# A graph layer whose attention branch moves from the node stage into an unrolled edge loop

## What was changed

The node stage makes only y: POOL normalises a tile, PE transposes it and multiplies it by the weights of y, ACT and DVE take turns to evacuate. The transposed tiles `xT` are kept. The edge loop is unrolled in all engines, its waits use constants, and all source indices are loaded ahead. Turns 0 to 24 of it also make q, k and v of one tile each, with the softmax of q every fifth turn; turns 25 to 32 make the softmax of k, the context and `mix_w`; turns 33 to 50 make the attention output, its norm, and its addition to the residual. In the combine stage s is added by matmuls on `xT` to the accumulation of the `wz` sums, and the attention's output and norm are gone. There are fewer matmuls that only keep PE busy there, and 14 in place of 4 ahead of the node stage. The diff is cut to its core:

```diff
--- before.py
+++ after.py
...
+                nc.gpsimd.tensor_scalar(xn[:, t % 8, :], resid[:, t, :], mv_x[:, t, 0:1], n_rstd[:, t:t + 1],
+                                        ALU.subtract, ALU.mult).then_inc(S["xn_ready"], 1)
...
-            def gather(k):
+            for j in range(8):
+                pool.wait_ge(y_stored[j], 16 * len(range(j, NT, 8)))
+            pool.wait_ge(S["edges_in"], 64)
+
+            for g in range(EG):
+                if g >= 4:
+                    pool.wait_ge(S["prod_ready"], g - 3)
                 for j in range(GT):
-                    pool.indirect_dma_start(xg[:, k, j, :], None, y_dram[:], bass.IndirectOffsetOnAxis(
-                        ap=idx_sb[:, k, j:j + 1], axis=0)).then_inc(rows_in[k], 16)
-
...
+            def qkv_evacuated(t):
+                act.wait_ge(S["qkv_ps"], t + 1)
+                A.activation(qs[:, t // TB % 2, t % TB, :], ps[:, 6, 0:HD], ACT.Identity, scale=n_inv[:, t:t + 1])
+                A.activation(kv[:, t, 0:2 * HD], ps[:, 6, HD:3 * HD], ACT.Identity, scale=n_inv[:, t:t + 1]).then_inc(S["qkv_sb"], 1)
...
+            for i in range(EDGE_TURNS):
...
+                evacuate(4 * i + 1)
+                silu(2 * i + 3)
+                if i < NT:
+                    qkv_evacuated(i)
...
+                evacuate(4 * i + 2)
+                evacuate(4 * i + 3)
...
+            def om_summed(first, end):
+                dve.wait_ge(S["om_sb"], end)
+                dve.wait_ge(S["resid_ready"], NT)
+                for t in range(first, end):
+                    last = V.scalar_tensor_tensor(om[:, t, :], om[:, t, :], ocol[:, 2, t:t + 1], gout_b[:], ALU.mult, ALU.mult)
+                link(last)
+                V.tensor_tensor(resid[:, first:end, :], resid[:, first:end, :], om[:, first:end, :], ALU.add).then_inc(S["om_added"], 1)
...
+            def sum_rows(i):
...
+                for j in range(TB):
+                    t = i * TB + j
+                    dve.wait_ge(S["gnn_ps"], t + 1)
+                    if t == 0:
+                        dve.wait_ge(S["om_added"], 13)
+                    V.scalar_tensor_tensor(resid[:, t, :], ps[:, j, 0:D], node_a_sb[:, t:t + 1], resid[:, t, :],
+                                           ALU.mult, ALU.add).then_inc(S["x_summed"], 1)
+                dve.wait_ge(S["x_summed"], (i + 1) * TB)
+                for j in range(TB):
+                    last = V.bn_stats(cstat[:, j, :], resid[:, i * TB + j, :])
+                link(last)
...
+            keep_busy(14, 7)
...
+            def projection(t):
+                pe.wait_ge(S["xT_sb"], t + 1)
...
+                for k in range(2):
+                    last = T.matmul(ps[:, bank, k * P:(k + 1) * P], xT[:, t, k, :], wys[:, k, 0, :], start=True, stop=True, skip_group_check=True)
+                last.then_inc(S["y_ps"], 1)
+
+            pe.wait_ge(S["wy_scaled"], 1)
+            transposes(0)
+            for t in range(1, NT):
+                transposes(t)
+                projection(t - 1)
+            projection(NT - 1)
...
-            with pe.Fori(0, EDGE_TURNS) as i:
-                weights(1, i * 2 + 1, None)
-                sums(i, 0)
-                hidden(0, i * 32 + 64, i * 2 + 1)
-                weights(2, i * 2 + 2, i * 4 + 1)
-                sums(i, 1)
-                weights(3, i * 2 + 2, i * 4 + 2)
-                hidden(1, i * 32 + 64, i * 2 + 2)
-                sums(i, 2)
-                weights(0, i * 2 + 3, i * 4 + 3)
-                sums(i, 3)
+            def qkv(t):
+                if t == 0:
+                    pe.wait_ge(S["cols_ready"], 1)
+                else:
+                    pe.wait_ge(S["qkv_sb"], t)
+                for k in range(2):
+                    last = T.matmul(ps[:, 6, 0:3 * HD], xT[:, t, k, :], wqkv[:, k, :], start=(k == 0), stop=(k == 1))
...
+            def attention(t):
+                pe.wait_ge(S["mixw_sb"], 1)
+                if t >= 2:
+                    pe.wait_ge(S["om_sb"], t - 1)
+                T.matmul(ps[:, 6 + t % 2, 0:D], zT[:, 4, t * P:(t + 1) * P], mix_w[:], start=True, stop=True).then_inc(S["om_ps"], 1)
+
+            def background_1(i):
+                if i < NT:
+                    qkv(i)
+                if i >= 7 and (i - 7) % TB == 0 and (i - 7) // TB < NODE_TURNS:
+                    q_transposes((i - 7) // TB, 0, 4)
+                if i == NT:
+                    k_maxima()
+                if i == NT + 1:
+                    k_bound()
+                if i == K0 + 1:
+                    context((0, 1), False)
+                if i == K0 + 2:
+                    context((2, 3), False)
+                if i == K0 + 3:
+                    context((4,), True)
+                if i == K0 + 4:
+                    context_turned()
+                if i == K0 + 5:
+                    mixing()
+                if OM0 <= i and 2 * (i - OM0) < NT:
+                    attention(2 * (i - OM0))
...
+            hidden(0)
+            hidden(1)
+            weights(0)
+            for i in range(EDGE_TURNS):
+                weights(4 * i + 1)
+                sums(4 * i)
+                hidden(2 * i + 2)
+                weights(4 * i + 2)
+                sums(4 * i + 1)
+                background_1(i)
+                weights(4 * i + 3)
+                hidden(2 * i + 3)
+                sums(4 * i + 2)
+                background_2(i)
+                weights(4 * i + 4)
+                sums(4 * i + 3)
...
-            def lin2_and_attention(i, j):
-                pe.wait_ge(S["gnn_sb"], i * TB + (j + 1))
-                nodes = slice((i * TB + j) * P, (i * TB + j + 1) * P)
-                for b, c0 in ((3, 0), (0, 64), (1, 128), (2, 192)):
-                    T.matmul(ps[:, j, c0:c0 + MUL], zT[:, b, nodes], wz[:, b, :], start=(b == 3), stop=False, skip_group_check=True)
-                T.matmul(ps[:, j, 256:512], zT[:, 4, nodes], mix_w[:], start=False, stop=True, skip_group_check=True).then_inc(S["gnn_ps"], 1)
...
+            def node_sums(i, j):
+                t = i * TB + j
+                if t >= TB:
+                    pe.wait_ge(S["x_summed"], t - 4)
+                nodes = slice(t * P, (t + 1) * P)
+                for k in range(2):
+                    T.matmul(ps[:, j, k * P:(k + 1) * P], xT[:, t, k, :], wys[:, k, 1, :], start=(k == 0), stop=False, skip_group_check=True)
+                for b, c0 in ((3, 0), (0, 64), (1, 128), (2, 192)):
+                    last = T.matmul(ps[:, j, c0:c0 + MUL], zT[:, b, nodes], wz[:, b, :], start=False, stop=True, skip_group_check=True)
+                last.then_inc(S["gnn_ps"], 1)
...
-                    keep_busy(22 if i == 0 else 12, 5, 256)
-
+                if i == 0:
+                    keep_busy(8, 6, 256)
             places(NODE_TURNS - 1)
...
```

More of the change, by code:

```diff
@@ L72, in link @@
         ins.then_inc(self.sem, 1)
[L73 to L80, removed]
+        self.eng.wait_ge(self.sem, self.n)
 def bc(ap, axis, n):
@@ L151, in program @@
[L151 to L159, removed]
+        flag_i = sb("flag_i", [1, 2], I32)
@@ L168, in program @@
[L168 to L175, removed]
@@ new lines, in program @@
+        h_f = sb("h_f", [P, 2, CHUNK])
+        h_flat = h_f[:].rearrange("p s c -> p (s c)")
+        sel = sb("sel", [P, 2, 4, 4, WIN])
+        hot = sb("hot", [P, TPT, WIN])
+        stage = sb("stage", [P, 2, 4, WIN])
+        dst_i = zq[:, 0:ET].bitcast(I32)
+        inw = zq[:, ET:2 * ET]
+        first_f = zq[0:1, 2 * ET:2 * ET + EG]
+        o = 2 * ET + EG
+        fc1_sb = zq[0:32, o:o + P]
+        fc1_hl = zq[0:32, o + P:o + 3 * P].rearrange("p (a c) -> p a c", a=2)
+        fc2_sb = zq[:, o + 3 * P:o + 5 * P]
@@ L265, in _ @@
+            sp.dma_start(first_i[:], dst_first).then_inc(S["edges_in"], 16)
             sp.dma_start(ea_sb[:], ea).then_inc(S["edges_in"], 16)
[L266 to L274, removed]
-                    sp.dma_start(y_v[:, bass.ds(i * TB + j, 1), :].rearrange("p a c -> p (a c)"), ysb[:, j, :]).then_inc(y_stored[j], 16)
@@ L291, in _ @@
-            sp.wait_ge(S["h_ready"], 2 * EDGE_TURNS - 1)
-            load_scalars(0, 2 * EDGE_TURNS * CHUNK, CHUNK)
-            sp.wait_ge(S["h_ready"], 2 * EDGE_TURNS)
-            load_scalars(1, (2 * EDGE_TURNS + 1) * CHUNK, CHUNK)
+            for t in range(NT):
+                if t % 2 == 0:
+                    sp.wait_ge(S["y_act"], t // 2 + 1)
+                else:
+                    sp.wait_ge(S["y_dve"], t // 2 + 1)
+                sp.dma_start(y_v[:, t, :], ysb[:, t % 8, :]).then_inc(y_stored[t % 8], 16)
@@ new lines, in _ @@
+            sp.wait_ge(S["prepared"], 1)
+            sp.wait_ge(S["es_stored"], 32)
+            for n in range(2):
+                load_scalars(n, n * CHUNK, CHUNK)
+            sp.dma_start(buf_dram[0:30 * P, :].rearrange("(p a) d -> p a d", p=P), bc(zero_row, 1, 30)).then_inc(S["zero_in"], 16)
```

(246 more changed lines are left out.)

904 lines of the change are left out of this document (372 added, 532 removed).

## What the kernel has to compute

```python
xn = _layernorm(x)
# graph convolution
s  = lin(xn, sc) * a                      # per node
y  = lin(xn, lin1) * a                    # per node
w  = silu(edge_scalars @ fc_w1) @ fc_w2   # per edge
mids = products(w, y[edge_src], edge_attr)
agg  = segment_sum(mids, edge_dst)        # edges sorted by dst
gnn  = c_s * s + c_x * lin(agg, lin2) * a
# linear attention over all nodes
q, k, v = split(rmsnorm(xn, g_pre) @ w_qkv, 3)
q = softmax(q, features) * SCALE
k = softmax(k, nodes)                     # plus 4 memory keys
context = k @ v
mix = rmsnorm((context @ q) @ w_out + b_out, g_out) + xn
x = x + gnn + mix
# experts: argmax of a gate, at most C rows for each expert
x = x + moe(_layernorm(x))
```

## Where the time went without the edit

| what | value |
|---|---|
| median of 3 runs | 1050.19 us (1050.07 to 1051.69) |
| profiled execution | 1048.92 us |
| its span | 1046.8 us, granted clock 0.942 |
| PE busy | 946.3 us (90%) |
| DVE busy | 730.9 us (70%) |
| POOL busy | 532.5 us (51%) |
| ACT busy | 371.9 us (36%) |

### Its profile

How to read it: one execution, slowest core, us unless ns; L and a number is a source line. 1 busy time by engine, 2 the same in 40 slices (tenths; PEclk the granted TensorE clock), 3 DMA queues, 4 the chain that set the end, 5 groups by cost and what they waited for, 6 DMA issues and landing times. The chain is left out here.

```text
span 1046.8 us, 22611 instructions
## 1 busy us (share of the span) xinstructions
PE 946.3 (90%) x6031; PEld 807.3 (77%) x6031; DVE 730.9 (70%) x1855; ACT 371.9 (36%) x958; POOL 532.5 (51%) x521
## 2 busy tenths in 40 slices
PE   1588679999999999999999999899963999999994
PEld 0366469999999999999999999798952666666664
DVE  5865569888888888888888888577751344444544
ACT  0356524444443444434444344243540222222220
POOL 2600227777777777777777777323352322222231
PEclk9889879999999999999999999997855999999998
DMA  8341214444444444444444444412141243434200
GB/s 302 153 199 45 71 38 114 115 119 117 116 117 119 116 117 118 117 115 118 120 116 116 118 118 117 118 53 78 52 149 56 86 138 119 136 128 129 86 19 8
DMA packets 83133, 114.80 MB, mean 110 GB/s; under 512 B 45470, under 2 KB 61376, under 8 KB 80546
## 3 DMA queue, kind: packets, MB, share of 16 engines
q0 software_dynamic: 24672, 70.72, 22.4%
q1 hardware_dynamic: 56242, 40.66, 13.5%
q10 hardware_dynamic: 2192, 3.08, 0.8%
HBM read 95.69 MB, written 21.77 MB: 112 GB/s over the span
## 5 line engine op out<-in xcount | busy, mean ns | idle before, releaser
L362 POOL DMA_INDIRECT w_sb<-y_dram,idx_sb x416 | 399.6, 961 | 211.7 <-issue 99.1
L1143 PE MATMUL ps<-region 128*128 128x96 f32 x2496 | 348.0, 276 | 0.0
L1143 PEld LDWEIGHTS ps<-region 128*128 128x128 f32 x2496 | 313.4, 193 | 0.0
L790 DVE TENSOR_TENSOR region<-ps,w_sb 128x384 f32<-128x384 f32 x416 | 210.4, 547 | 0.0
L1141 PE MATMUL ps<-region 128*128 128x96 f32 x832 | 170.1, 286 | 2.9 <-DVE region L790 2.0
L532 ACT COPY region<-ps 64x96 f32<-64x96 f32 x208 | 48.3, 232 | 288.9 <-PE ps L1143 285.0
L1115 PE MATMUL ps<-fc_r,h_r 128*128 128x256 f32 x836 | 146.9, 298 | 3.0 <-DVE h_r L777 3.0
L1141 PEld LDWEIGHTS ps<-region 128*128 128x128 f32 x832 | 127.0, 191 | 24.0 <-issue 8.4
L786 DVE TENSOR_TENSOR region<-ps,w_sb 128x256 f32<-128x256 f32 x208 | 88.2, 424 | 59.7 <-DMA w_sb<-y_dram,idx_sb 55.8
L1115 PEld LDWEIGHTS ps<-fc_r,h_r 128*128 128x128 f32 x836 | 118.0, 192 | 6.0 <-issue 3.7
L1275 PE MATMUL ps<-zT 128*128 128x256 f32 (+1 forms) x512 | 111.9, 379 | 0.0
(11 more groups left out here) (189 smaller groups left out, 1055.0 us busy)
## 6 DMA issues: line engine op xcount, KB each, us to landing
w_sb<-in_w SPq DMA_DIRECT2D x8, 1024.0 KB, 4.7
zT<-in_w SPq DMA_DIRECT2D x8, 1024.0 KB, 5.1
es_r<-es_hl SPq DMA_DIRECT2D x212, 32.0 KB
w_sb<-y_dram,idx_sb POOLq DMA_INDIRECT x416
buf_dram<-zT POOLq DMA_DIRECT2D x1, 4156.5 KB, 11.9
es_hl<-zT POOLq DMA_DIRECT2D x2, 1696.0 KB, 7.8
idx_sb<-in_src SPq DMA_DIRECT2D x208, 1.0 KB
zT<-buf_dram SPq DMA_DIRECT2D x8, 408.0 KB, 6.2
```

Source lines behind the costliest of these rows:

```text
L362: pool.indirect_dma_start(xg[:, k, j, :], None, y_dram[:], bass.IndirectOffsetOnAxis(ap=idx_sb[:, k, j:j + 1], axis=0)).then_inc(rows_in[k ...
L790: last = V.tensor_tensor(prod[:, b, j, 128:512].rearrange("p (c a u) -> p c a u", c=3, a=2), bc(w[:, j, 128:256].rearrange("p (a u) -> p a ...
L1143: last = T.matmul(bank[:, :, c - 1:8:8 - c], prod[:, b, j, c * P:(c + 1) * P], bc(m[:, 0:c + 1:c], 1, 2), start=False, stop=(j == GT - 1 a ...
```

## Expected

The prediction took the edge loop to be bound by PE, busy for 519 of 522.9 us. It summed 62 (head) + 560 (loop) + 100 (combine) + 240 (experts) = 962 us, with 930 to 1000 us as the range.

## Timing with the edit

The kernel now needs 2.9% more time.

| | before | after |
|---|---|---|
| median | 1050.39 us | 1080.37 us |
| ratio to before, 95% interval | | 1.029 [1.0272, 1.0307] |
| span of the profiled execution | 1046.8 us | 1077.8 us |
| head, to the first sum matmul | 146.4 us | 75.0 us |
| edge loop, to the last sum matmul | 524.5 us | 623.9 us |

The table cuts the stages at TensorE's matmuls in the two traces. (In the changed kernel and its variants the loop is cut 0.5 us behind the first sum matmul: 75.01 against 74.48 us here.) The head lost 71 us, the loop gained 99 us, and the combine stage did not shrink. The kernel is 2.9% slower.

The account below looks back on a forecast made before the run.

Parts of the forecast that it names:

- a start of the loop at 62 us: Head: transposing and projecting y, plus loads, warm-up and filling of the loop, lets the loop start at 62 us, not 150.
- a loop of 560 us: Edge loop: 522.9 us before, 62 us of moved work added, 25 us of shorter turns taken off, about 560 us.
- a combine stage of 100 us: Combine stage: 134.1 us before, less 35 us of DVE work for the attention's norm, about 100 us.
- experts of 240 us: Experts' stage: 239.8 us before, expected to keep 240 us.
- the way to slower: Edge loop: background ops hold up DVE and PE in turn; turns 12.5 us, loop 650, kernel 1052; chance of slower 0.06.
- 62 us of matmuls: Edge loop: 38.2 us of q, k and v plus 24 us of q transposes, context and attention output; PE has no room.
- The 25 us for constant waits and preloaded indices: Edge loop: turns shorten by 25 us in all, since POOL, busy 390 of 522.9 us, loses the rest between gathers.
- 35 us off: Combine stage: statistics, scaling, addition and small steps of the attention's norm, about 7 us of DVE in each of five turns.
- the y stage by TensorE, 25 us: Head: transposing and projecting y streams 512 columns a tile against 768 for q, k and v; 25 tiles need about 25 us.

## Review

### Why the prediction was wrong

The prediction was 962 us, faster, with 930 to 1000 us as the range; measured were 1080.37 us, 2.9% slower. It summed a start of the loop at 62 us, a loop of 560 us, a combine stage of 100 us and experts of 240 us. It named turns of 12.5 us, by background work that holds up VectorE and TensorE in turn, as the way to slower, with a chance of 0.06.

**The main cause.** In nine of the 52 turns of the unrolled loop VectorE stands in order behind a function of ScalarE (exponents or roots) that needs a table load of 1.28 us. The low part of silu, which TensorE needs for the edge weights, is queued behind it. TensorE waits for that low part 27.3 us in all and runs at half clock (granted clock 0.5) for 57.8 us of the loop, in the same nine turns. With those reads of VectorE moved half a turn later, and with them one piece of the context on TensorE, the kernel took 1031.54 us in place of 1080.37: 48.8 us less, and 1.6% faster than before the change (0.9837 [0.9821, 0.9854]). So the place of these reads alone makes the difference between faster and slower. Of the 50.4 us that the loop lost by the move (623.9 to 573.5 us), about 26 are the waits themselves (27.3 us before the move, 1.6 after) and the rest, some 24, is what the half clock cost: TensorE's busy time for the same 4488 recorded matmuls fell by 25.4 us (582.6 to 557.2).

**The step that failed first: moved work was priced by its busy time alone.** The loop was put at 523 us, plus 62 us of matmuls, less 25 us. That sum leaves no place for a wait of one engine for another. The loop took 623.9 us in place of 560; with the reads moved it took 573.5, 13.5 more than forecast. The way to slower that was named is the one that happened, in nine turns of 15.2 to 18.3 us rather than in all of them (mean turn 12.0 us, 623.9 / 52, where 12.5 was named). Its chance of 0.06 was too low: in the changed kernel's code, though not among the lines of its diff shown, the sum of q's exponents stands ahead of the low part in VectorE's order, and the exponents stand at the end of ScalarE's turn.

**What bounds the loop before was read wrongly.** The prediction said TensorE, by 519 of 522.9 us busy. The trace of the kernel before shows POOL's gathers back to back, one every 1.25 us, in groups of eight a turn: 10.0 us of a turn of 10.1 us. VectorE waits 55.8 us in all for gathered rows, but only 0.4 us from 150 to 200 us, where rows lay ready; the turns 1 to 4 there take 9.5 us each. So the other engines, TensorE among them, could do a turn in 9.5 us. The two lines, first of 155 to 672 us, then of 150 to 200 us (total, times, longest):

```profile
DVE region L786 <- DMA w_sb<-y_dram,idx_sb: 55.8, 141, 1.1
```

```profile
DVE region L786 <- DMA w_sb<-y_dram,idx_sb: 0.4, 1, 0.4
```

In the changed kernel a turn with almost no background takes 9.93 us, with q, k and v 10.81 and with the attention output 10.37: the matmuls of q, k and v take 1.5 us of TensorE a turn and lengthen it by 0.7. The matmuls moved into the loop take 64 us (62 were forecast); with the reads moved, the turns 1 to 50 grew by 42 us in all (502.6 to 544.7). Turn 0 grew from 12.0 to 23.0 us; that is no moved work, and more is said of it below.

**The 25 us for constant waits and preloaded indices were not there.** They were to come from POOL's idle time between gathers. In the kernel before 0.30 us of idle time stands ahead of nearly every gather, most of it with no releaser but the issue itself, and in the unrolled loop it is the same 0.30 us. A turn with almost no background fell by less than 0.2 us, from 10.1 to 9.93. The loop came near the forecast of 560 us all the same when the reads were moved, the fillers of the combine stage put back and a zero fill issued later (567.4 us), by luck: a saving that was not there and room on TensorE that had been denied cancel for the most part.

**The combine stage: the time taken off VectorE came back on TensorE.** The prediction took 35 us off for VectorE's statistics, scaling and addition, and nothing for TensorE. VectorE's busy time did fall from 77.6 to 38.7 us, and its part of the chain that ended last from about 56 to 16 us. But TensorE's part of that chain rose from about 57 to 104 us, and the stage went from 136.5 to 139.6 us. TensorE now has the matmuls of s in place of those of the attention output, 16 records of fillers (matmuls that only keep it busy) in place of 124, about the same busy time (106.2 us before, 106.5 after), and a clock of 0.56 in place of 0.76. The chain that ended last, in the turn at 750 us, is TensorE throughout (start, length, what):

```profile
750.76 1.60 PE ps L1289 x8
752.37 0.76 PE ps L1308 x4
753.12 0.52 PE ps L1298 x2
753.64 0.85 PE ps L1287 x4
754.50 1.60 PE ps L1289 x8
```

One tile takes 3.7 us there, and 1.96 us in the turn at 732 us, at full clock. With the fillers of before put back alone the stage took 122.9 us at a clock of 0.83, and the kernel 1063.61 us. In that run the fillers themselves take about 31 us of the chain, where they took 5 in the kernel before, with VectorE's work beside them. The 23 us that still lie between 122.9 us and the forecast of 100 were not separated by a run.

**The start of the loop: 75 us in place of 62.** The prediction priced the y stage by TensorE, 25 us. POOL set its pace: it normalises a tile in 1.22 us (median), is busy for 32.9 us with 25 tiles, from 14.7 to 52.8 us, and TensorE, which has 29.7 us of work there, waits 5.9 us for it. The gathers then wait for the store of y until 64.6 us. Behind that, a zero fill of 4.1 MB stood ahead of the third load of edge scalars, and turn 0 took 22.6 us; with the fill cut up and issued later alone it took 12.2 us and the kernel 1071.07 us. The gain in the head was 71 us, where 88 were forecast.

**What was right.** The experts' stage did not change (239.4 and 239.3 us). With all three causes taken away the kernel took 1005.88 us, 4.1% faster than before: the plan of the change pays, and the changed kernel's order of work gave that back. It is still some 44 us above the forecast of 962: about 12 at the start of the loop, 7 in the loop and 23 in the combine stage.

### What to carry to other kernels

Before work is moved into a loop as background, write down for each engine what stands behind each wait in its queue: a read of another engine's result belongs behind the work that feeds the bound engine, at a place where the result has long been there. A short wait of TensorE can be paid twice, once as idle time and once at half clock (here some 26 and 24 us). Work taken off one engine shortens a stage only as far as the next engine allows: write down what that one needs there. A modelled busy share near 100% doesn't name the bound; look for the engine whose instructions follow each other at a fixed period, here POOL with a gather every 1.25 us.

### What the runs showed of the hardware that was not expected

A gather of POOL costs 0.95 us and then 0.30 us with nothing to wait for, in a hardware loop and in an unrolled one alike (the kernel before, then the one with the reads moved):

```profile
402.48 0.95 POOL L362 DMA_INDIRECT w_sb<-y_dram,idx_sb  x1 [0.30 <-issue]
403.73 0.94 POOL L362 DMA_INDIRECT w_sb<-y_dram,idx_sb  x1 [0.30 <-issue]
```

```profile
439.20 0.95 POOL L358 DMA_INDIRECT rows_buf<-y_dram,idx_sb  x1 [0.30 <-issue]
440.45 0.95 POOL L358 DMA_INDIRECT rows_buf<-y_dram,idx_sb  x1 [0.30 <-issue]
```

The granted clock stayed at 0.5 from 742 to 844 us of the changed kernel, a stretch in which the records show PE busy for 71 of 102 us. A part of it:

```profile
750.00:800.00 50.00, 43.36 (x204) 41.88 (x203) 14.63 (x66) 9.76 (x24) 12.68 (x14) 0.50 0.23 77
```
